# Scores in bf16 pieces and every product of the loop in 128x32 column tiles

## The edit

- Scores: q and k are split into three bf16 pieces in place of two fp32r pieces. A score product contracts over 128 rows (two heads, eight pairs of pieces, eight elements), and is issued as four products with 32 keys each in column tiles. The features of q and k are reordered in the weights for this, and DMA alone lays q out; GpSimd makes the second and third piece.
- All small products of batches 0 to 7 are issued as four 128x32 column tiles; transposes become products with the identity.
- The loop over batches 2 to 5 is written out as straight code.
- Per chunk: the scores two chunks ahead, then PV, then the small step.
- The DMA queue's order around the q and k transfers changes with it; at the start q's layout is cleared once.

```diff
+NP = 3
+K_PARTS = (0, 0, 0, 1, 1, 1, 2, 2)
+U = H // 2
...
-    qsplit = sb("qsplit", [P, 2, S], F32R)
-    ksplit = sb("ksplit", [P, 2, SC], F32R)
-    sq = sb("sq", [P, S], F32R)
-    sk = sb("sk", [P, SC], F32R)
-    kst = sb("kst", [P, 2, G, SC], F32R)
-    qrep = sb("qrep", [P, G, S])
-    qst = sb("qst", [P, 2, G, J, S], F32R)
+    qsplit = sb("qsplit", [P, NP, S], BF16)
+    ksplit = sb("ksplit", [P, NP, SC], BF16)
+    qrest = sb("qrest", [P, S])
+    krest = sb("krest", [P, SC])
+    sq = sb("sq", [P, S], BF16)
+    sk = sb("sk", [P, SC], BF16)
+    kst = sb("kst", [P, 2, U, SC], BF16)
+    qst = sb("qst", [P, 2, U, 2, S], BF16)
...
-    qd = nc.dram_tensor("q_parts", [2, P, S], F32).ap()
-    kd = nc.dram_tensor("k_parts", [2, P, SC], F32).ap()
+    qd = nc.dram_tensor("q_parts", [2, NP, P // 2, S], BF16).ap()
+    kd = nc.dram_tensor("k_parts", [NP, P, SC], BF16).ap()
...
     def rounds(eng, one):
 
-        for i in range(-2, lo):
-            one(i, i % 2, parts(i, B))
-        with eng.Fori(0, (hi - lo) // 2) as r:
-            for p in range(2):
-                one(lo + p + 2 * r, p, parts(lo, B))
-        for i in range(hi, B + 1):
+        for i in range(-2, B + 1):
             one(i, i % 2, parts(i, B))
 
...
-                if isinstance(i, int) and i < 0:
-                    sp.wait_ge(xb_ready, i + 2)
-                    load_rows(i + 2)
+                sp.wait_ge(xb_ready, i + 2)
+                load_rows(i + 2)
...
-                if not isinstance(i, int) or i >= 0:
-                    sp.wait_ge(kst_in, 64 * (i + 1))
-                    sp.wait_ge(qrep_in, 64 * (i + 1))
-                sp.wait_ge(taken[BANK["q2"]], number("q2", i))
-                sp.dma_start(qd.rearrange("c p s -> p c s"), qsplit[:].bitcast(F32)).then_inc(qd_in, 16)
-                sp.wait_ge(taken[BANK["k2"]], number("k2", i))
-                sp.dma_start(kd.rearrange("c p s -> p c s"), ksplit[:].bitcast(F32)).then_inc(kd_in, 16)
...
-            if "qk1" in steps and (not isinstance(i, int) or i >= 0):
-                sp.wait_ge(xb_ready, i + 2)
-                load_rows(i + 2)
             if "k2" in steps:
-                sp.wait_ge(qd_in, 16 * (i + 2))
+                q = 1 - p
                 if not isinstance(i, int) or i >= 0:
-                    sp.wait_ge(qst_ready, i + 1)
-                for c in range(4):
-                    sp.dma_start(qrep[32 * c:32 * c + 32],
-                                 qd[c // 2].rearrange("(g r) s -> r g s", g=G)).then_inc(qrep_in, 16)
-                sp.wait_ge(kd_in, 16 * (i + 2))
+                    sp.wait_ge(qst_in, QST_IN * (i + 1))
+                sp.wait_ge(qlow_ready, i + 2)
+                for half in range(2):
+                    sp.dma_start(qd[half].rearrange("n p s -> p n s"), qsplit[64 * half:64 * half + 64]).then_inc(qd_in, 16)
+                if not isinstance(i, int) or i >= 0:
+                    sp.wait_ge(kst_in, KST_IN * (i + 1))
+                sp.wait_ge(klow_ready, i + 2)
+                sp.dma_start(kd.rearrange("n p s -> p n s"), ksplit[:]).then_inc(kd_in, 16)
+                sp.wait_ge(qd_in, QD_IN * (i + 2))
+                if isinstance(i, int) and i == -1:
+                    sp.wait_ge(qst_cleared, 1)
                 if not isinstance(i, int) or i >= 1:
                     sp.wait_ge(scores_done, CH * i)
-                for c in range(4):
-                    sp.dma_start(kst[32 * c:32 * c + 32, q].bitcast(F32),
-                                 kd[c % 2].rearrange("(g r) s -> r g s", g=G)).then_inc(kst_in, 16)
+                for half in range(2):
+                    rows = qd[half].rearrange("n (e u) s -> (n e) (u s)", u=U)
+                    at = 64 * half
+                    sp.dma_start(qst[at:at + 2 * NP * E, q, :, half, :],
+                                 rows.unsqueeze(0).broadcast_to([2, NP * E, U * S])).then_inc(qst_in, 16)
+                    at += 2 * NP * E
+                    sp.dma_start(qst[at:at + 2 * E, q, :, half, :], rows[0:2 * E]).then_inc(qst_in, 16)
+                sp.wait_ge(kd_in, KD_IN * (i + 2))
+                for half in range(2):
+                    at = 64 * half
+                    for part in range(NP):
+                        n = K_PARTS.count(part)
+                        rows = kd[part:part + 1, 64 * half:64 * half + 64].rearrange("o (e u) s -> o e (u s)", u=U)
+                        sp.dma_start(kst[at:at + n * E, q].rearrange("p u s -> p (u s)"),
+                                     rows.broadcast_to([n, E, U * SC])).then_inc(kst_in, 16)
+                        at += n * E
...
-        def mm(out_, l, r, start=True, stop=True, **k):
+        def mm_whole(out_, l, r, start=True, stop=True, **k):
             return nc.tensor.matmul(out_, l, r, start=start, stop=stop, **k)
 
+        def mm_columns(out_, l, r, start=True, stop=True):
+            for n in range(P // 32):
+                last = mm_whole(out_[32 * n:32 * n + 32], l[:, 32 * n:32 * n + 32], r, start, stop,
+                          tile_position=(0, 32 * n), skip_group_check=True)
+            return last
+
+        def turn_columns(out_, l, ident):
+            return mm_columns(out_, l, ident)
+
         def step(name, i, p):
+            beside_scores = 0 <= i < B
+            mm = mm_columns if beside_scores else mm_whole
+            turn = turn_columns if beside_scores else nc.tensor.transpose
...
-                        last = nc.tensor.transpose(bank[:, kt * S + n * P:kt * S + (n + 1) * P],
+                        last = turn(bank[:, kt * S + n * P:kt * S + (n + 1) * P],
...
             for jj in range(J // 2):
-                last = mm(psS[:, c % 2, jj * 2 * S:(jj + 1) * 2 * S], kst[:, p, g, kt * P:(kt + 1) * P],
-                          qst[:, p, g, 2 * jj:2 * jj + 2, :])
+                u = J // 2 * g + jj
+                for n in range(P // 32):
+                    last = mm_whole(psS[32 * n:32 * n + 32, c % 2, jj * 2 * S:(jj + 1) * 2 * S],
+                              kst[:, p, u, kt * P + 32 * n:kt * P + 32 * n + 32], qst[:, p, u], tile_position=(0, 32 * n))
             last.then_inc(scores_done, 1)
...
-                last = mm(psO[32 * j:32 * j + 32, g, :], vaug[:, p, kt, G * g + j, :], p2[:, c % NP2, j * S:(j + 1) * S],
+                last = mm_whole(psO[32 * j:32 * j + 32, g, :], vaug[:, p, kt, G * g + j, :], p2[:, c % NP2, j * S:(j + 1) * S],
                           start=kt == 0, stop=kt == KT - 1, tile_position=(0, 32 * j), skip_group_check=True)
             last.then_inc(pv_done, 1)
 
         def one(i, p, steps):
             cross = not isinstance(i, int) or 0 <= i < B
             for c in range(CH):
-                if cross and c + 1 < CH:
-                    scores(i, p, c + 1)
-                if cross and c == CH - 1 and "k2" in steps:
-                    scores(i + 1, 1 - p, 0)
+                if cross and c + 2 < CH:
+                    scores(i, p, c + 2)
+                if cross and c + 2 >= CH and "k2" in steps:
+                    scores(i + 1, 1 - p, c + 2 - CH)
+                if cross:
+                    times_v(i, p, c)
                 for name, _ in SLOTS.get(c, ()):
                     if name in steps:
                         step(name, i, p)
-                if cross:
-                    times_v(i, p, c)
             if isinstance(i, int) and i == -1:
                 pe.wait_ge(vaug_cleared, 2)
                 scores(0, 0, 0)
+                scores(0, 0, 1)
...
-        def split(name, i, dst, n, bias, high_ready):
+        def split(name, i, dst, rest, n, bias, high_ready):
 
             bank = read(name, i)
             V.tensor_scalar(dst[:, 0, :], bank[:, 0:n], bias, None, ALU.add).then_inc(high_ready, 1)
             dve.wait_ge(high_ready, i + 2)
-            took(name, V.scalar_tensor_tensor(dst[:, 1, :], bank[:, 0:n], bias, dst[:, 0, :].bitcast(F32),
-                                              ALU.add, ALU.subtract))
+            took(name, V.scalar_tensor_tensor(rest[:], bank[:, 0:n], bias, dst[:, 0, :], ALU.add, ALU.subtract))
...
+                wait_apart(pool, w, taken[BANK["q2"]], number("q2", i))
+                Q.tensor_copy(qsplit[:, 1, :], qrest[:]).then_inc(qmid_ready, 1)
+                wait_apart(pool, w, qmid_ready, i + 2)
+                Q.tensor_tensor(qsplit[:, 2, :], qrest[:], qsplit[:, 1, :], ALU.subtract).then_inc(qlow_ready, 1)
+                wait_apart(pool, w, taken[BANK["k2"]], number("k2", i))
+                Q.tensor_copy(ksplit[:, 1, :], krest[:]).then_inc(kmid_ready, 1)
+                wait_apart(pool, w, kmid_ready, i + 2)
+                Q.tensor_tensor(ksplit[:, 2, :], krest[:], ksplit[:, 1, :], ALU.subtract).then_inc(klow_ready, 1)
                 if not isinstance(i, int) or i >= 0:
                     for name in ("nq", "nk"):
                         pool.wait_ge(filled[BANK[name]], number(name, i, 1))
-                pool.wait_ge(khigh_ready, i + 2)
```

(74 more changed lines are left out.)

## What the kernel has to compute

```python
q, k, v = x @ Wq + bq, x @ Wk + bk, x @ Wv + bv            # one head of 128
x = layernorm(x + softmax(q @ k.T * scale) @ v @ Wo + bo)
q = (x @ Wq + bq).reshape(B, 256, 16, 8)                   # 16 heads of 8
k, v = ((ctx @ W + b).reshape(B, 512, 16, 8) for W, b in ((Wk, bk), (Wv, bv)))
scores = einsum('blhe,bshe->bhls', q, k)
x = layernorm(x + einsum('bhls,bshd->blhd', softmax(scale * scores), v) @ Wo + bo)
e = argmax(x @ router.T)                                   # one of 8 experts
x = layernorm(x + (silu(x @ gate[e].T) * (x @ up[e].T)) @ down[e].T)
```

## The kernel as it stood

| what | value |
|---|---|
| time, median of 3 runs | 351.63 us (349.76 to 352.74) |
| the profiled execution's own time | 352.99 us |
| its span | 351.2 us |
| TensorE (PE) matmul busy | 292.6 us, 83% |
| TensorE weight loads (PEld) busy | 171.5 us, 49% |
| VectorE (DVE) busy | 178.0 us, 51% |
| ScalarE (ACT) busy | 174.4 us, 50% |
| GpSimd (POOL) busy | 130.1 us, 37% |
| granted TensorE clock, mean | 0.944 |
| DMA moved | 36.82 MB, mean 105 GB/s |

### One profiled run, no edit

The page is one execution under the profiler, slowest core; times in us unless marked ns, Lnnn a source line. Parts: engine busy times, 40 slices in busy tenths (PEclk is TensorE's granted clock), DMA queues, the critical chain, the costliest instruction groups (busy, mean ns, idle before and its releaser), DMA issues. The chain is left out here.

```text
span 351.2 us, 6751 instructions
## 1 busy us (share of the span) xinstructions
PE 292.6 (83%) x2077; PEld 171.5 (49%) x2077; DVE 178.0 (51%) x533; ACT 174.4 (50%) x250; POOL 130.1 (37%) x161
## 2 busy tenths in 40 slices
PE   2745699999998999999999999999931079999980
PEld 1614454455545555545546545444421047877760
DVE  1244523447637656656764772533266005667761
ACT  1202266765765666666667665775700114454440
POOL 4024407216315524623723631520032002667674
PEclk9999899999999999999999999999985558999997
DMA  6108998187079059139229308100070022300000
GB/s 177 30 26 214 397 278 193 39 231 160 2 204 203 1 142 236 31 108 245 51 45 266 77 30 233 26 15 2 0 200 17 7 62 63 79 22 30 21 25 6
DMA packets 32383, 36.82 MB, mean 105 GB/s; under 512 B 3409, under 2 KB 24404, under 8 KB 32224
## 3 DMA queue, kind: packets, MB, share of 16 engines
q1 hardware_dynamic: 29216, 32.66, 36.4%
q0 software_dynamic: 1248, 2.14, 1.9%
q10 hardware_dynamic: 1888, 1.64, 1.7%
HBM read 25.00 MB, written 11.88 MB: 105 GB/s over the span
## 5 line engine op out<-in xcount | busy, mean ns | idle before, releaser
L505 ACT ACTIVATE p<-psS 128x1024 f32<-128x1024 f32 x128 | 131.0, 1024 | 67.3 <-PE psS L369 66.8
L369 PE MATMUL psS<-qst,kst 128*128 128x512 f32 x256 | 94.4, 451 | 0.0
L369 PE MATMUL psO<-p,vaug 128*32 128x256 f32 x1024 | 81.8, 391 | 0.4 <-ACT p L505 0.4
L369 PEld LDWEIGHTS psS<-qst,kst 128*128 128x128 f32 x256 | 38.7, 190 | 52.1 <-issue 49.0
L753 POOL TENSOR_SCALAR qst<-qrep,weights_sb 128x1024 fp32r<-128x1024 f32 x32 | 35.4, 1120 | 5.4 <-DMA qrep<-q_parts 5.4
L369 PEld LDWEIGHTS psO<-p,vaug 128*32 128x32 f32 x1024 | 20.2, 108 | 35.0 <-issue 19.3
L768 POOL DMA_INDIRECT slots<-x2s,slot x16 | 16.5, 1029 | 43.1 <-DVE slot L112 40.7
L732 POOL TENSOR_TENSOR xb<-xrow,bias_rows_sb 128x256 f32<-128x256 f32 x8 | 5.9, 736 | 61.0 <-DMA xrow<-x 61.0
L1269 POOL DMA_INDIRECT out<-y,xs x23 | 23.8, 1037 | 5.2 <-issue 5.2
L1141 DVE TENSOR_TENSOR hid<-silu,psU 128x352 f32<-128x352 f32 x23 | 12.0, 522 | 23.6 <-ACT silu L1240 23.6
L1265 POOL TENSOR_TENSOR rstd<-ve,half 128x1 f32<-128x1 f32 x23 | 13.0, 567 | 26.2 <-DVE ve L1158 26.0
(11 more groups left out here) (140 smaller groups left out, 418.9 us busy)
## 6 DMA issues: line engine op xcount, KB each, us to landing
kst<-k_parts SPq DMA_DIRECT2D x32, 256.0 KB, 5.5
k_parts<-ksplit SPq DMA_DIRECT2D x8, 512.0 KB, 3.7
qrep<-q_parts SPq DMA_DIRECT2D x32, 128.0 KB, 3.5
gu<-gate_up SPq DMA_DIRECT2D x1, 2816.0 KB, 12.5
ctxb<-ctxT SPq DMA_DIRECT2D x8, 256.0 KB, 6.6
q_parts<-qsplit SPq DMA_DIRECT2D x8, 256.0 KB, 2.6
xs<-slots SPq DMA_DIRECT2D x23, 66.0 KB, 1.8
outputs_and_sums<-oS SPq DMA_DIRECT2D x20, 64.0 KB, 2.5
```

What stands on the lines that cost most here:

```text
L369: return nc.tensor.matmul(out_, l, r, start=start, stop=stop, **k)
L505: nc.scalar.activation(p2[:, c % NP2, :], psS[:, c % 2, :], ACT.Exp, scale=SCALE, bias=-CEILING).then_inc(probs_ready, 1)
```

## On the chip

Change in run time: +36.8%.

The kernel after took 480.47 us (median of 4 runs, 479.27 to 483.25) against 351.93 us for the kernel before: 1.368 times as long, 95% interval 1.359 to 1.376. The forecast was 321 us. Some kernels' runs fall into a faster and a slower group; ratios and intervals count the faster runs alone.

A forecast was written before the change was run, and what follows sets the result against it. TensorE was taken to set the pace in the loop over eight batches: 1.70 - 1.49 us over 112 chunks (23.5 us) plus 2.7 us in the last batch, about 26, taken as 30 with VectorE's relief: 321 us, range 304 to 337.

The forecast's parts named there:

- if k's pieces arrive within 14 chunks: Loop over batches: GpSimd's four spreads of q fewer and four splitting operations more a batch stay off the path on this condition.
- 1.49 us a chunk: TensorE's chunk after the change: 1.44 us of products plus 0.05 us of stalls of chains between slots, DMA and VectorE; before 1.70.
- TensorE's own term: TensorE's products per chunk: 0.50 us each for scores and PV, 0.44 us for small products, 1.44 us in all.
- the 0.44 us for small products: TensorE, average cost per chunk of the small products, taken from the kernel before and kept unchanged in the forecast.
- The slower way that it named: Score steps: bf16 column tiles stream one after another, 1.05 us more each, about 450 us; slower in any way had chance 0.06.
- The gain from one tile shape: TensorE's scores: with all products in one tile shape, their weight load need not stand still 0.41 us behind PV.
- Scores two chunks ahead let it run through short stalls: ScalarE in the loop: its 1.02 us and other work stay below TensorE's chunk, and scores two chunks ahead bridge short stalls.
- forecast gain: Whole kernel: 30 us saved in all, about 26 us from the chunks, the rest allowed for GpSimd's relief of VectorE.
- the 23.5 and 2.7 us of the forecast: Savings in the loop: 0.21 us over 112 chunks, 23.5 us; in the last batch 0.17 us over 16 chunks, 2.7 us.
- The further relief that the forecast hoped for from VectorE: VectorE: GpSimd's relief of it may give back some more beyond about 26 us, so 30 us was taken in all.

## Review

### Why the prediction was wrong

The forecast was 321 us, range 304 to 337, and the time 480 us, where the kernel before takes 352 us.

- **Main cause, and the step that failed.** The forecast gave the new loads of q and k no time. It put them off the path "if k's pieces arrive within 14 chunks", about 21 us at its 1.49 us a chunk, and never asked how long a load takes. In the batch that starts at 193 us, k was there 41 us after the batch's first exponential (193.09 to 234.48 us). A load whose source begins with a replica dimension of 2 or 3 ran on 2 or 3 of the 16 DMA engines: the DMA share during the wait was 0.13 and 0.19, with 2.0 and 3.0 packets in flight. TensorE waited 138 us in all for k. With the replicas written to DRAM first and loaded as 64 and 128 rows, the kernel took 357.1 us, 123 us less; k alone so treated gave 81 us of it. The same fault put into the kernel before, whose products are the old ones, made it 436 us. The rule is on the Trainium skill's page "DMA: Bandwidth & Descriptors", in "Why a DMA increments its semaphore by 16 and not by 1": the number of engines is the largest up to 16 that divides the size of the slowest dimension (of those larger than 1) on both sides. This trace agrees, with 3.0 and 2.0 packets in flight for 3 and 2 replicas and 8.1 where k was loaded as 8 groups of 8 rows; for k loaded as 128 rows 13.3 were in flight, not the full 16.
- **It could have been priced.** In the kernel before the loads of q and k keep the DMA engines at a share of 0.98 to 1.06 for 8 us a batch. Two or three engines in place of 16 make that 43 to 64 us, an estimate (8 us times 16/3 and 16/2), more than a whole batch of 28 us. Measured were 28.9 us from the first load's issue to the scores (205.59 to 234.48 us), still more than the slack. And since q's and k's writes wait for the start of a batch and the scores for k, the transfer chain becomes the length of a batch: it stays at 39 to 43 us whether scores go one or two chunks ahead (473.6 and 480.5 us).
- **Clock.** In the wait TensorE's granted clock fell: it was 1.00 from 219 to 223 us, with the last product ended at 219.1 us, and 0.50, the 1.2 GHz level, from 223 to 235 us. The next batch's first scores took 1.04 us where others take 0.60. From the first exponential to the fourth, the third to eighth batches take 5.6 us on average, and 4.6 us in a run that leaves their loads out: about 1 us a batch, a consequence and not a cause.
- **TensorE's own term was right.** It said 0.50 us each for scores and PV and eight bf16 products side by side; measured 0.43 us each; the 0.44 us for small products were not measured apart. The last batch, which waits for no further load, is 3.7 us shorter than before, where 2.7 us were forecast. The slower way that it named, column tiles one after another at 450 us, did not occur, though its time lay near the measured one: that is chance.
- **The gain from one tile shape was there, but not on the path.** The weights of the scores no longer stand still for 0.41 us. With the replicas made in DRAM, whole tiles in place of column tiles make batches 0 to 6, without the steps from a batch's last exponential to the next one's first, 16.1 us longer with scores two chunks ahead and 10.1 us with one. The whole kernel differs by 0.6 us, less than the spread of its runs, and by 4.3 us: with the faster chunks TensorE waits for k instead (19.8 against 1.7 us, two chunks ahead). So this gain, too, hung on the transfers that the forecast left out.
- **"Scores two chunks ahead let it run through short stalls", said of ScalarE, was wrong.** With the replicas made in DRAM, scores one chunk ahead and the small step ahead of PV took 338.7 us against 357.1 us; two ahead alone costs 12 to 16 us. About half of the difference lies in the steps into the next batch, as k is wanted a chunk sooner. Within the batches ScalarE, which works in order, reaches its small steps earlier and stands there 2.0 and 2.4 us a batch, against 0.7 and 1.5 us. That this standing is the other half is argued, not shown: moving the two stops back shortened the batches by 2 us in all and lost it to the wait for k.
- **What remained of the forecast gain:** about 15 us (338.7 against 353.7 us, 0.959, 0.948 to 0.971), half of the 30 us, with the replicas made in DRAM and the order of before. In its profile the chunks inside the batches gave 22.4 us and the last batch 3.0 us, close to the 23.5 and 2.7 us of the forecast; longer steps into the next batch took 8.5 us of it, a later first chunk 3.2 us. The further relief that the forecast hoped for from VectorE does not show. Not tried: the straight code in place of the loop by itself, the bf16 pieces by themselves, and the writes of q and k ahead of the load of the attention outputs.

### What to carry to other kernels

Read the first dimension of both sides of each DMA in a diff: a broadcast put outermost can leave most DMA engines idle, and a DMA share of n/16 while a core waits is its mark. Make replicas where the leading dimension is still the 64 or 128 rows, even at the price of more bytes. If a chain of transfers must close within a batch, price it before calling it off the path; a gain elsewhere then shortens the time that it has. Running one engine further ahead did not pay here: the in-order engine behind it stood at work that the one in front had not made yet, and the data were wanted sooner.

### What the hardware showed that was not expected

More engines do not give their full rate to every pattern: an 8 KB packet of k took 313 ns with 3 engines at work, 407 ns with 16 (13.3 in flight, 128 partitions) and 588 ns with 8 (8.1 in flight, loads into 64 partitions). So 8 engines carried about 112 GB/s where 3 carried 79. Which shared part limits them was not tested. And the issue of a DMA itself took longer behind loads on two engines: loads of 16 rows of q took 2.89 and 4.46 us to issue there, against 0.60 us where the load ahead of them was cut into one DMA for each replica, and 0.56 to 0.72 us for others on that queue. What the queue waits for then, the traces do not show.
